# Block-sparse attention by two heads in the rows of one fp32r matmul, in place of four heads in three bf16 parts

### What does this kernel compute?

```python
q = (x @ Wq + bq).reshape(B, N, H, Dh).transpose(0, 2, 1, 3)      # k and v likewise
att0 = einsum('bhqd,bhkd->bhqk', qb[:, :, 0], k) * scale          # block 0: all keys
out0 = einsum('bhqk,bhkd->bhqd', softmax(att0), v)
bi = arange(1, nb)
widx = stack([bi, bi - 1, minimum(bi + 1, nb - 1)], axis=1)       # other blocks: three of them
att = einsum('bhnqd,bhnwkd->bhnqwk', qb[:, :, 1:], kb[:, :, widx]) * scale
p = softmax(where(valid, att, -inf))
out = concatenate([out0, einsum(p, vb[:, :, widx])]) @ Wo + bo
```

### What does the change do?

`attend` takes 32 groups of two heads. q and k are stored in DRAM as two fp32r parts of 4 bytes each, and three products of parts (48 rows) are kept for each head. Each head has 64 of the 128 contraction rows; `qs` holds a block's queries of both heads side by side, with zeros in the other head's rows, so one matmul gives both heads. Four further rows per head mark a query's and a key's block, with -2^100 where the key must not be seen: GpSimd's zeroing of corners goes. GpSimd spreads the loaded q into `qs` instead. The values are stored by the projection in the layout in which `attend` wants them, with their column of ones, and are no longer built by GpSimd. Attention is stored group by group, and `finish` loads it in pieces of 32 elements. In `project` one subtraction gives the low part, in place of a subtraction, a copy and another subtraction.

```diff
-GH = 4
+GH = 2
-Q_PART = (0, 0, 0, 1, 1, 2)
-K_PART = (0, 1, 2, 0, 1, 0)
+Q_PART = (0, 1, 0)
+K_PART = (0, 0, 1)
...
-        qs = [sb(f"qs{i}", [P, GH, N], BF16) for i in range(BUFS)]
-        ks = [sb(f"ks{i}", [P, GH, N + 2 * BLK], BF16) for i in range(BUFS)]
+        q_in = [sb(f"q_in{i}", [P, N], F32) for i in range(BUFS)]
+        qs = [sb(f"qs{i}", [P, NBLK, GH, BLK], F32R) for i in range(BUFS)]
+        ks = [sb(f"ks{i}", [P, N + 2 * BLK], F32R) for i in range(BUFS)]
...
             def max_unit(g, buf, turn, v):
...
+                if v < WINDOWS:
                     for i in range(2):
+                        qb = 2 * v + 1 + i
+                        n = min(WIN, N - (qb - 1) * BLK)
+                        if n > BLK:
+                            last = pe.matmul(out[:, i * WIN:i * WIN + n], q[:, qb].rearrange("p j i -> p (j i)"),
+                                             k[:, qb * BLK:qb * BLK + n], start=True, stop=True)
                 else:
+                    first = BLK + (v - WINDOWS) * 512
+                    last = pe.matmul(out[:], q[:, 0].rearrange("p j i -> p (j i)"), k[:, first:first + 512], start=True, stop=True)
...
             def exp_unit(g, buf, u):
...
+                def scores(at, t, first, n):
+                    return pe.matmul(exp_ps[u % 2][:, at:at + n * P], k[:, t * P:(t + 1) * P],
+                                     q[:, first:first + n].rearrange("p b j i -> p (b j i)"), start=True, stop=True)
+                if u < 2:
+                    for i in range(8):
+                        last = scores(i * P, 8 * u + 1 + i, 0, 1)
+                elif u == 2:
+                    scores(0, 8, 14, 4)
+                    scores(512, 0, 0, 2)
+                    last = scores(768, PAIRS, NBLK - 2, 2)
                 else:
+                    scores(0, u - 2, 2 * (u - 3), 4)
+                    last = scores(512, u + 6, 2 * (u + 5), 4)
                 last.then_inc(exp_full, 1)
...
+            def value(buf, half, j, t, u, src, dst, first, last_):
+                quad = 32 * (GH * half + j)
+                return pe.matmul(o_ps[quad:quad + VC, dst * BLK:(dst + src.stop - src.start) * BLK],
+                                 vals[buf][:, t, j], blocks[:, u, src, j], start=first, stop=last_,
+                                 skip_group_check=True)
...
+            def spread(g, buf, turn):
+                pool.wait_ge(q_loaded[buf], (turn + 1) * 16 * QK_LOADS)
+                wait(pool, exp_full, (g - BUFS + 1) * UNITS)
+                wait(pool, q_spread, g * GH)
+                for j in range(GH):
+                    rows = slice(j * HROWS, (j + 1) * HROWS)
+                    pool.tensor_copy(qs[buf][rows, :, j], q_in[buf][rows].rearrange("p (b i) -> p b i", i=BLK)
+                                     ).then_inc(q_spread, 1)
...
-            def corners(g, c):
-                pool.wait_ge(exp_done, g * BU + GH * (c + 2))
...
-    attn_scr = nc.dram_tensor("attn_scr", [B, N, D], F32, kind="Internal").ap()
+    attn_scr = nc.dram_tensor("attn_scr", [B, HG, P, PAIRS, GROWS], F32, kind="Internal").ap()
```

More of the change, by code:

```diff
@@ L141, in project @@
         xT_lo = sb("xT_lo", [P, 2, DC, TOK], F32R)
-        part = [sb(f"part{i}", [P, 2, QK, TOK], BF16) for i in range(3)]
-        rest = sb("rest", [P, QK, TOK], F32)
-        v_out = sb("v_out", [P, 2, SUB, D], F32)
+        part_hi, part_lo = sb("part_hi", [P, 2, QK, TOK], F32R), sb("part_lo", [P, 2, QK, TOK], F32R)
+        v_out = sb("v_out", [P, 2, HG, SUB, GH * VC], F32)
         raw = [sb(f"raw_{n}", [P, W_COLS[w]], F32) for w, n in enumerate("gud")]
@@ L314, in step @@
                         act.wait_ge(qk_done, t.n * QK + c + 1)
[L315 to L319, removed]
+                        act.activation(part_hi[:, t.odd, c], qk_ps[:, c], ACT.Identity,
+                                       bias=bias[:, c:c + 1]).then_inc(hi_done, 1)
             run_steps(act, TILES, 1, step, peel=PEEL)
@@ L381, in attend @@
 def attend(nc, parts, v_scr, attn_scr):
-    AU, BU, CH = 10 * GH, 5 * GH, 4
-    CP = PAIRS // CH
+    UNITS, MAXES, CH = 10, 20, 2
+    WINDOWS = NBLK // 2
+    CP = 4
     WIN = 3 * BLK
-    VC = DH + 1
     BUFS = 3
[L396 to L415, removed]
+    EARLY = 6
+    M_AT = len(Q_PART) * DH
+    MARK_AT = M_AT + 2
+    MARKS = 4
+    HROWS = P // GH
+    UNSEEN = -2.0 ** 100
     with ExitStack() as ctx:
@@ L427, in attend @@
         vals = [sb(f"vals{i}", [P, PAIRS + 1, GH, VC], F32) for i in range(BUFS)]
[L428 to L441, removed]
+        prob = sb("prob", [P, UNITS, 1024], F32)
+        mx = [sb(f"mx{i}", [P, NBLK + 4], F32) for i in range(BUFS)]
+        m_hi = sb("m_hi", [P, P], F32R)
+        m_lo = sb("m_lo", [P, P], F32R)
+        oT = [sb(f"oT{i}", [P, 512], F32) for i in range(CH)]
@@ L442, in attend @@
+        rsum = sb("rsum", [P, 2 * CP, GH], F32)
+        attn = sb("attn", [P, CH, 2 * CP, GROWS], F32)
         max_ps = [ps(f"max_ps{i}", [P, 512], F32) for i in range(2)]
         exp_ps = [ps(f"exp_ps{i}", [P, 1024], F32) for i in range(2)]
[L444 to L449, removed]
@@ L472, in attend @@
[L472 to L482, removed]
-            for g in range((GROUPS - 2) // BUFS * BUFS, GROUPS):
-                body(g, g % BUFS, g // BUFS, True, min(2, GROUPS - 1 - g))
@@ new lines, in attend, with groups, run @@
+        qk_g = parts.rearrange("s t b c (h r) n -> s t (b c h) r n", r=GROWS)
+        o_g = attn_scr.rearrange("b g p (h c i) r -> b g c p h (i r)", h=2, c=CH)
+        def groups(body):
+            def run(eng):
+                for g in range(BUFS):
+                    body(g, g, 0, g > 0, 2)
+                with eng.Fori(1, (GROUPS - 2) // BUFS) as i:
+                    for k in range(BUFS):
+                        body(i * BUFS + k, k, i, True, 2)
+                for g in range((GROUPS - 2) // BUFS * BUFS, GROUPS):
+                    body(g, g % BUFS, g // BUFS, True, min(2, GROUPS - 1 - g))
+            return run
@@ new lines, in load_q @@
+            def load_q(g, buf):
+                wait(sp, q_spread, (g - BUFS + 1) * GH)
+                if isinstance(g, int) and g < BUFS:
+                    sp.wait_ge(buf_zeroed[buf], ZEROED)
+                for j in range(GH):
+                    for s, part in enumerate(Q_PART):
+                        at = j * HROWS + s * DH
+                        sp.dma_start(q_in[buf][at:at + DH], qk_g[part, 0, g, j * DH:(j + 1) * DH]
+                                     ).then_inc(q_loaded[buf], 16)
@@ new lines, in load_k, with load_v @@
+            def load_k(g, buf):
+                wait(sp, exp_full, (g - BUFS + 1) * UNITS)
+                for j in range(GH):
+                    for s, part in enumerate(K_PART):
+                        at = j * HROWS + s * DH
+                        sp.dma_start(ks[buf][at:at + DH, BLK:BLK + N].bitcast(F32),
+                                     qk_g[part, 1, g, j * DH:(j + 1) * DH]).then_inc(k_loaded[buf], 16)
+            def load_v(g, buf):
+                wait(sp, pv_done, (g - BUFS + 1) * CH)
+                v_g = v_scr[g // HG, g % HG]
+                out = vals[buf][:].rearrange("p t j r -> p t (j r)")
+                sp.dma_start(out[BLK:P, 0:PAIRS], v_g[BLK:P, 0:PAIRS]).then_inc(v_in[buf], 16)
+                sp.dma_start(out[0:BLK, 1:PAIRS + 1], v_g[0:BLK, 1:PAIRS + 1]).then_inc(v_in[buf], 16)
@@ L632, in _ @@
+            for g in range(GROUPS):
+                if g < BUFS:
+                    pool.wait_ge(marked[g], 16 * MARK_LOADS)
+                spread(g, g % BUFS, g // BUFS)
         @block.tensor
@@ L667, in max_unit @@
                 last.then_inc(max_full, 1)
             def exp_unit(g, buf, u):
-                c, j = u // GH - 1, u % GH
                 if u == 0:
-                    pe.wait_ge(m_in, (g + 1) * 32)
-                    pe.wait_ge(m0_in, (g + 1) * 32)
-                wait(pe, exp_done, g * BU + u - 1)
-                out = exp_ps[u % 2]
-                q, k = qs[buf][:, j], ks[buf][:, j]
-                if c < 0:
-                    for t in range(1, PAIRS + 1):
-                        last = pe.matmul(out[:, (t - 1) * BLK:t * BLK], k[:, t * P:(t + 1) * P],
-                                         q[:, 0:BLK], start=True, stop=True)
-                else:
-                    for off, col, first, n in TILES_OF_CHUNK:
-                        t, query = c * CP + off, c * CP * P + first
-                        last = pe.matmul(out[:, col:col + n], k[:, t * P:(t + 1) * P],
-                                         q[:, query:query + n], start=True, stop=True)
+                    pe.wait_ge(m_in, (g + 1) * 16 * M_LOADS)
@@ new lines, in value, with values_first @@
+            def value(buf, half, j, t, u, src, dst, first, last_):
[3 more added lines that the diff above has]
+                                 skip_group_check=True)
+            def values_first(g, buf, turn, u):
```

(113 more changed lines are left out.)

452 lines of the change are left out of this document (177 added, 275 removed).

### What did one profiled run look like?

How to read it: one execution, slowest core, us unless ns; L and a number is a source line. 1 busy time by engine, 2 the same in 40 slices (tenths; PEclk the granted TensorE clock), 3 DMA queues, 4 the chain that set the end, 5 groups by cost and what they waited for, 6 DMA issues and landing times. The chain is left out here.

```text
span 1537.0 us, 38621 instructions
## 1 busy us (share of the span) xinstructions
PE 1313.7 (85%) x13812; PEld 977.0 (64%) x13812; DVE 1066.1 (69%) x2034; ACT 789.3 (51%) x1198; POOL 762.1 (50%) x967
## 2 busy tenths in 40 slices
PE   7899457988888688769888798479999999999997
PEld 6788414544444454435444455368999999999986
DVE  4975556655555455446555562279999999999996
ACT  4556202554444344335444457356666666666664
POOL 2675641323222222213222233269888888888875
PEclk9999756999998899979998999779999999999999
DMA  7788899655687636873668700322222221222210
GB/s 246 243 286 280 222 131 118 84 83 86 92 109 113 82 55 96 108 97 59 95 96 108 106 19 20 103 79 60 64 66 69 69 69 62 63 68 69 69 36 28
DMA packets 170231, 154.20 MB, mean 100 GB/s; under 512 B 80240, under 2 KB 156656, under 8 KB 170096
## 3 DMA queue, kind: packets, MB, share of 16 engines
q1 hardware_dynamic: 170096, 152.31, 48.7%
HBM read 89.66 MB, written 52.63 MB: 93 GB/s over the span
## 5 line engine op out<-in xcount | busy, mean ns | idle before, releaser
L816 DVE TENSOR_REDUCE at_mx<-at_max_ps 128x2 f32<-128x384 f32 x512 | 277.8, 557 | 260.3 <-PE at_max_ps L656 221.2
L779 ACT ACTIVATE at_prob<-at_exp_ps 128x1024 f32<-128x1024 f32 x256 | 258.4, 1030 | 314.3 <-PE at_exp_ps L686 313.6
L615 POOL TENSOR_TENSOR at_tick<-at_one 128x1 f32<-128x1 f32 x80 | 15.4, 193 | 538.8 <-ACT at_prob L779 465.6
L656 PE MATMUL at_max_ps<-at_ks,at_qs 128*64 128x192 bf16 (+1 forms) x2048 | 192.7, 279 | 72.5 <-DMA at_qs<-at_zero 37.6
L686 PE MATMUL at_exp_ps<-at_qs,at_ks 128*128 128x256 bf16 (+1 forms) x1280 | 166.1, 263 | 31.1 <-issue 28.4
L656 PEld LDWEIGHTS at_max_ps<-at_ks,at_qs 128*64 128x64 bf16 x2048 | 80.0, 116 | 172.7 <-issue 113.4
L712 PE MATMUL at_o_ps<-at_prob,at_vals 128*17 128x256 f32 (+1 forms) x2560 | 161.5, 348 | 8.9 <-issue 6.8
L686 PEld LDWEIGHTS at_exp_ps<-at_qs,at_ks 128*128 128x128 bf16 x1280 | 112.9, 101 | 79.9 <-issue 46.8
L1092 PE MATMUL fi_gu_ps<-fi_wgu_hi,fi_ax_hi 128*128 128x512 f32 (+1 forms) x384 | 144.6, 376 | 1.8 <-DVE fi_h L1275 1.8
L1093 PE MATMUL fi_gu_ps<-fi_wgu_hi,fi_ax_lo 128*128 128x512 f32 (+1 forms) x384 | 144.3, 376 | 0.0
L1094 PE MATMUL fi_gu_ps<-fi_wgu_lo,fi_ax_hi 128*128 128x512 f32 (+1 forms) x384 | 144.0, 375 | 0.0
(11 more groups left out here) (159 smaller groups left out, 3221.1 us busy)
## 6 DMA issues: line engine op xcount, KB each, us to landing
parts<-pr_part SPq DMA_DIRECT2D x96, 256.0 KB, 2.5
at_qs<-parts SPq DMA_DIRECT2D x96, 256.0 KB
at_ks<-parts SPq DMA_DIRECT2D x96, 256.0 KB
fi_x_kept<-fi_x SPq DMA_DIRECT2D x64, 136.0 KB, 2.0
pr_x_in<-in_L_attn_x_dram SPq DMA_DIRECT2D x16, 512.0 KB, 4.6
v_scr<-pr_v_out SPq DMA_DIRECT2D x16, 512.0 KB, 3.4
attn_scr<-at_attn SPq DMA_DIRECT2D x64, 128.0 KB, 2.1
fi_a_in<-attn_scr SPq DMA_DIRECT2D x64, 128.0 KB, 2.0
```

Source lines behind the costliest of these rows:

```text
L656: last = pe.matmul(out[rows, i * WIN:i * WIN + cols], q[:, qb * BLK:(qb + 1) * BLK], k[:, first:first + cols], start=True, stop=True)
L779: act.activation(prob[c % 2][:, j], exp_ps[u % 2][:], ACT.Exp, scale=SCALE).then_inc(exp_done, 1)
L816: dve.tensor_reduce(mx[buf][:, j * PAIRS + 2 * w:j * PAIRS + 2 * w + 2], max_ps[v % 2][:, 0:2 * WIN].rearrange("p (i k) -> p i k", i=2), A ...
```

### How long did it take before?

| | before |
|---|---|
| device time, median of three | 1545.9 us (1540.93 to 1548.98) |
| profiled execution, its own time | 1538.75 us |
| its span | 1537.0 us |
| PE busy | 1313.7 us (85%) |
| DVE busy | 1066.1 us (69%) |
| ACT busy | 789.3 us (51%) |
| POOL busy | 762.1 us (50%) |
| mean granted clock | 0.916 |
| DMA moved | 154.20 MB, 170231 packets, 80240 of them under 512 B |

### Faster or slower?

Run time went down by 5.7%.

| | before | after |
|---|---|---|
| device time, median | 1546.12 us (4 runs) | 1456.92 us (4 runs, 1454.44 to 1459.85) |
| ratio | | 0.9427, 95% interval 0.9397 to 0.9458 |
| span of the profiled execution | 1537.0 us | 1454.6 us |
| mean granted clock | 0.916 | 0.957 |
| first maxima matmul of `attend` | 208.0 us | 225.3 us |

The span is 82.4 us shorter. By the last two lines, `attend` from its first maxima to the first matmul of `finish` went from 775.8 to 675.4 us (-100.4), it began 17.3 us later, and `finish` took 553.2 and 553.9 us. So all of the gain lies in `attend`, and the later start takes a part of it back.

A forecast was written before the change was run, and what follows sets the result against it. The prediction took TensorE to bound the attention stage: 4 us net times 16 groups gives 64 us, the start about 15, less about 10 for stores and small loads, hence 1475 us, range 1405 to 1600.

The forecast's parts named there:

- TensorE sets the pace of the attention stage: Attention stage: TensorE's instructions run almost without gap for some 40 us per four heads; VectorE and ScalarE wait for it.
- The work of four heads falls from 36 to 34 us: TensorE in attention: maxima 4.2, scores 5.1, values 6.7, transposes 1, so 17 us per two heads, 34 for four, against 36.
- The stall and its slow clock shrink from 9 to 6 or 7 us, with the number of instructions: Attention groups: fewer instructions shorten the issue stall and slow clock behind it from 9 to perhaps 6 or 7 us.
- Net 64 us from the groups: Attention stage: a net gain of 4 us for each group of four heads, times 16 groups, 64 us.
- The start gives 15 us: Start of attention: only two heads are loaded and reduced before the first scores, a gain of about 15 us.
- About 10 us lost to larger stores and to 128-byte pieces: Projection's larger stores and the last stage's loads in 128-byte pieces: a loss of about 10 us together.
- The way to slower: fp32r under 256 columns at the rate of full fp32, 0.42 us for 192: Attention matmuls: 12 us more per two heads, kernel about 1,860 us, or 1,600 if partial; chance of slower overall 0.36.

### Why was the prediction right, and which steps of it were not?

The main cause of the measured gain: TensorE no longer stands still for its own code. Before, 112.4 us of the attention stage were idle time put down to issue; each of the 24 pieces of over 1 us ended 1.2 to 2.3 us after a packet of 16 KB of instructions had landed, and behind most of them TensorE ran at its lower clock, 1.2 GHz, for some 3 to 6 us. After, this idle time is zero. The number that shows the cause: with its code kept and the bytes of its q and k loads cut to a sixteenth from the fourth group on, the kernel before went from 1543.6 to 1408.6 us, and the stalls inside its passes went; the same cut took 5 us from the changed kernel, which fetches nothing in its loop. So the fetches were late because bulk data was in their way.

How the change ends them is shown for a part. Before, the loop over the groups was about 3,800 instructions a pass, and 17 packets were moved again in each of its three passes; the changed loop is about 1,450, and none is moved. Made nine groups long again (about 4,200 instructions, three passes), the changed kernel gave 28 us back. With over 300 more instructions a group and nothing else changed in the work (about 2,400 instructions a pass, nine passes), it went from 1456.9 to 1560.0 us, though a group away from the head of a pass took 20.1 us as before. Both are about 13 us for each return to the start of the loop, two of them and eight. The kernel before has two returns: that explains some 26 us of what it lost, 22.0 us of its idle time among them. The other 90.4 us of idle time stood inside passes (53.5) and in the straight groups outside the loop (36.9), and neither run brought it back. Whether it went because there is less code to fetch, or because the loads now fill the DMA engines for some 12 us at a time in place of 25 to 30, stays open.

The forecast of 1475 us, faster, was 18 us from the 1456.9 measured. Step by step:

- *TensorE sets the pace of the attention stage.* Right for the most part: before and after it is the engine that the others wait for, but after the change TensorE waits for VectorE's maxima, 55.2 us in all, which the forecast had put at nothing.
- *The work of four heads falls from 36 to 34 us.* Wrong in sign. Two heads take 18.41 us of TensorE and 20.15 with the waits for VectorE, 40.3 for four; the old work, measured where its code came in time, takes 36.5, of which TensorE is busy 36.0. So the arithmetic is about level, 36.8 against 36.0, and the wait that the forecast left out makes most of the difference. By the starts within one group, the maxima took 6.1 us in place of 4.2, the scores 5.7 in place of 5.1, the values 5.9 in place of 6.7. Both small matmuls were priced too low: 0.135 us in place of at most 0.12 for 192 columns, 0.115 in place of 0.09 for 128.
- *The stall and its slow clock shrink from 9 to 6 or 7 us, with the number of instructions.* The direction was right, and the size was the main miss. Before they were about 13 us for four heads (49.7 in the loop, less 36.5), and after they are none. The forecast named no mechanism and scaled them down with the number of instructions; they were late fetches of code, and all of them went.
- *Net 64 us from the groups.* The stage gave 100.4 us: a larger gain from the stalls, less a loss in the work. Two misses of opposite sign left the total close, so that the forecast came within 18 us is in part luck.
- *The start gives 15 us.* Wrong: the first maxima came 17.3 us later. The stage's first work came at 191.65 us in place of 178.42, since the projection ended later (its stores are the likely reason: the DMA share from 75 to 150 us rose from 0.88 to 1.00; no run tried it); and from there to the first maxima it took 33.7 us in place of 29.6, the last of it a wait for GpSimd's spreading of q.
- *About 10 us lost to larger stores and to 128-byte pieces.* A loss of 13 us came ahead of the attention stage, by those two starts; the 128-byte pieces cost next to nothing, the last stage took 553.9 us against 553.2.
- *The way to slower: fp32r under 256 columns at the rate of full fp32, 0.42 us for 192.* It didn't come: 0.135 us.

What stays open beside this: with pieces of 64 columns the changed kernel stalled inside its passes when each head's pieces followed one another, and almost only at the heads of passes when the heads took turns, with the same loads and as much code. Which alignment of a fetch with a burst of loads makes it late was not tried.

The Trainium skill ("Runtime: NRT & Kernel Launch", "Instruction fetch mechanics") gives the rule for the head of a pass: a taken branch out of the window stops the engine for a fetch. The trace agrees: with few bytes in the way the kernel before still lost 4.6 to 5.5 us there. The page prefers straight code to loops; here the loop of 1,450 instructions ran without a stall, while the straight groups of the kernel before lost 36.9 us (5.27 of it at 263.01 us) and those of the changed kernel nothing.

### What carries over to other kernels?

Idle time "issue" in the middle of a run of matmuls, where the program has no wait, with a packet of instructions that lands just before the engine goes on, is late code: look for it, and count the instructions of the loop, before pricing its arithmetic. A change that makes a matmul do the work of two can gain nothing in TensorE's time (36.8 us busy for four heads against 36.0 here) and still win through the code and the loads that it changes; moving bulk loads out of the way would have served the old arithmetic too, which ran at 36.5 us for four heads against 40.3 when its code came in time. A stall's price includes the time behind it at the lower clock: the 7.1 us of idle at one head of a pass came with 5.7 us of slower matmuls.

### What did the runs show of the hardware that was not expected?

- Code loading showed as a loss of 112.4 us of idle time in one stage, and as none in the same stage when a pass is 1,450 instructions. A packet of 16 KB took 0.9 to 2.0 us from its start to its landing in these runs, in a stall or out of one; a late one started late.
- A return to the start of a loop of 2,400 to 4,200 instructions cost about 13 us with full loads, some 6 to 8 us of it idle and the rest at the lower clock; with the loads cut, 4.6 to 5.5 us of idle in the kernel before.
- Bulk transfers cost 5 us at most where no code was fetched, and 135 us in the kernel before, by the cut of its loads (1543.6 to 1408.6).
- fp32r matmuls of 128, 192 and 256 columns took 0.115, 0.135 and 0.12 us: nearly one price.
- Values products of 17 rows and 64 columns took 1.90 us for the largest group of them when two heads and two halves took turns over four quarters of the output's rows, and 3.64 us when each head's pieces followed one another in the same quarter. With the pieces in turn a group took the same 18.41 us as with whole products; one head after the other the kernel was 178 us slower (1737.5 against 1560.0), 34 of it idle time put down to issue (96.8 against 62.4).
